# First stage of a two-layer graph-attention kernel: weights split earlier, the first tile's product in two parts

## Chip, core and metric

The kernel runs on one core of one Trainium2 chip. Its time is device microseconds (us) from start to end of the program. Five engines work side by side, each through its own list of instructions: TensorE (PE, with its weight loads shown as PEld), VectorE (DVE), ScalarE (ACT), GpSimd (POOL) and SyncE (SP), which here only issues transfers. They meet through semaphores.

## What is computed

Two pre-norm residual layers over 2048 nodes of 512 features with one 2048 x 2048 adjacency. What the change touches is the first norm and the first projection:

```python
h = jnp.maximum(_layernorm(x, axis=-1), 0.0)
x = x + _L0_gnn_ref(h, adj, L0_gnn_W_seq, L0_gnn_a1, L0_gnn_a2, L0_gnn_W_out, L0_gnn_b_out)
...
    seq = (x @ W_seq).reshape(N, H, DH)                # 16 heads of 32
    score1 = jnp.einsum('nhd,d->hn', seq, a1)
    score2 = jnp.einsum('nhd,d->hn', seq, a2)
    scores = score1[:, :, None] + score2[:, None, :]
    scores = jax.nn.leaky_relu(scores, negative_slope=ALPHA)
    scores = scores + (1.0 - adj)[None, :, :] * MASK_VAL
    attn = jax.nn.softmax(scores, axis=-1)
    hidden = jnp.einsum('hij,jhd->ihd', attn, seq).reshape(N, D_IN)
```

The second layer is a like attention with 8 heads, followed by four dense layers; both stay as they are.

## The kernel before

The program is a row of blocks: the first transform, the attention of layer 0, a middle transform, the attention of layer 1, and the dense layers. Only the first transform is touched. It goes through the 2048 nodes in 16 tiles of 128 and makes, for each tile, `h = relu(norm(x))`, the 512 value columns `h @ W`, and 32 score columns `h @ (W a)`. Beside that it turns the adjacency (16 transfers of 1 MB) into a byte mask.

Every product is made nearly exact in fp32r: both sides are split into a high part (cut by ScalarE on its way) and a low part, the remainder (VectorE: original minus high), and three products are added: high by high, high by low, low by high. `w_parts[0]` and `w_parts[1]` hold the two parts of the weights, in two halves `q` of 272 columns each: 256 value columns (`QF`) and 16 score columns. The weights' score columns are not loaded. They are made on TensorE as `wt` (W transposed) times `a_blk` (line 1023), land in PSUM bank 7, and are split from there (lines 848 and 937).

One tile's way: SP loads x (`load_x`), VectorE takes mean and variance (`stats_of`, lines 645 to 650), GpSimd the inverse root (line 797), VectorE normalizes (`normal`, line 880, gives `xn`), TensorE turns it (`turn`, line 979), ScalarE takes relu as the high part (`high`, line 806), VectorE the remainder (`low`, line 885), TensorE makes 24 matmuls (`product`, lines 683 to 686), and ScalarE copies scores and values out of PSUM (`take`, lines 811 and 813). `w_part(k)` (line 839) and `w_rest(k)` (line 926) split the k-th of four blocks of rows of W; each is one instruction on ScalarE and one on VectorE. `keep_warm` (line 657) are matmuls of the unit matrix whose result nobody reads.

The order on each engine is the order in which its function is written. All engines run a step loop `s = 1 .. 16`: TensorE turns tile `s` and then multiplies tile `s - 1`. What stands ahead of this loop is written out by hand, and that is where the change is. SP issues x0, x1, the two halves of W, x2, adjacency 0, x3, and then adjacency and x tiles in turn, each of which waits until its buffer (one of four) is read. ScalarE's own queue issues `a_blk` and `wt`. The first product waits for all of it: for the split score columns (`wa_low`), for all four remainders (`w_low`) and for `low_ready`.

Of the kernel before, what the change touches and what calls it, by code (L numbers as in the profile page):

```python
# [12 lines left out]
ACT = mybir.ActivationFunctionType  # L13
AX = mybir.AxisListType

P = 128
N = 2048
F = 512
NT = N // P
KT = F // P  # L20
# [11 lines left out]
WQ = F // 2 + S2  # L32
# [657 lines left out]
def first_transform(nc, tag, x_dram, adj_t, w_dram, wt_dram, a_dram, v, mask, e_col, w, wt, a_blk, w_parts, xs, adj, acc, e_row,  # L690
# [6 lines left out]
    QF = F // 2  # L697
# [52 lines left out]
    def out_banks(b):  # L750

        return ps[:, 2 + 2 * b:4 + 2 * b, :]

    with nc.Block() as block:

        @block.sync
        def _(sp):
            def load_x(t):
                if t >= 4:
                    sp.wait_ge(xn_ready, t - 3)  # L760
                sp.dma_start(xs[:, t % 4, :], x_dram[rows(t), :]).then_inc(x_loaded[t % 4], 16)

            def load_adj(u):
                if u >= 4:
                    wait_masked(sp, u - 4)
                sp.dma_start(adj[:, u % 4, :, :].rearrange("p a i -> p (a i)"), adj_t[u]).then_inc(adj_loaded[u % 4], 16)

            load_x(0)
            load_x(1)
            for k in range(2):  # L770
                sp.dma_start(w[:, 2 * k:2 * k + 2, :], w_dram[2 * P * k:2 * P * (k + 1), :].rearrange("(a p) f -> p a f", p=P)
                             ).then_inc(w_loaded[k], 16)
            load_x(2)
            load_adj(0)
            load_x(3)
            for u in range(1, NT):
                load_adj(u)
                if u + 3 < NT:
                    load_x(u + 3)
# [20 lines left out]
        @block.scalar  # L800
        def _(act):
            def high(t):
                act.wait_ge(turned, t + 1)
                if t >= 2:
                    act.wait_ge(summed, t - 1)
                act.activation(h_parts[0][:, t % 2, :, :], ps[:, t % 2, :].rearrange("p (k i) -> p k i", i=P),
                               ACT.Relu).then_inc(high_ready, 1)

            def take(t):
                act.wait_ge(summed, t + 1)  # L810
                act.activation(sc[:, t, :].rearrange("p (q h) -> p q h", q=2), out_banks(t % 2)[:, :, QF:WQ],
                               ACT.Copy).then_inc(s_out, 1)
                act.activation(vh[:, t, :, 0:D].rearrange("p (q h) d -> p q h d", q=2),
                               out_banks(t % 2)[:, :, 0:QF].rearrange("p q (h d) -> p q h d", d=D),
                               ACT.Copy).then_inc(v_out, 1)

            def to_mask(u):
                b, q = u // 4, u % 4
                act.wait_ge(adj_loaded[u % 4], 16 * (u // 4) + 16)
                act.activation(mask[:, 4 * q:4 * q + 4, block_of(b)], adj[:, u % 4, :, :], ACT.Copy,  # L820
                               scale=float(TWO8)).then_inc(masked, 1)

            def empty_rows(b):
                act.wait_ge(counted, b + 1)
                act.wait_ge(const, 7)
                act.activation(e_row[:, block_of(b)], ps[:, 6, :], ACT.Relu, bias=most[:, :],
                               scale=float(TWO8) / 2.0).then_inc(e_ready, 1)

            def take_rows(n):
                act.wait_ge(rows_turned, n + 1)  # L830
                act.activation(s_rows[:, rows(n)], ps[:, 7, rows(n)], ACT.Copy).then_inc(rows_out, 1)

            def take_row(n):
                act.wait_ge(row_spread, n + 1)
                act.activation(s1_first[:, rows(n, BL)], ps[:, 6, :], ACT.Copy).then_inc(row_out, 1)

            def w_part(k):
                act.wait_ge(w_loaded[k // 2], 16)
                act.activation(w_parts[0][:, k, :, 0:QF], w[:, k, :].rearrange("p (q f) -> p q f", q=2),
                               ACT.Copy).then_inc(w_high, 1)  # L840

            act.dma_start(a_blk[:, :, :], a_dram.rearrange("p (k c) -> p k c", c=SC)).then_inc(wa_loaded, 16)
            act.dma_start(wt[:, :, :], wt_dram.rearrange("(k p) f -> p k f", p=P)).then_inc(wa_loaded, 16)
            high(0)
            w_part(0)
            w_part(1)
            act.wait_ge(wa_summed, 1)
            act.activation(w_parts[0][:, :, :, QF:WQ], ps[:, 7, 0:KT * SC].rearrange("p (k q c) -> p k q c", q=2, c=S2),
                           ACT.Copy).then_inc(wa_high, 1)
            high(1)  # L850
            for k in range(2, KT):
                w_part(k)
            for s in range(1, NT + 1):
                if 2 <= s < NT:
                    high(s)
                for u in CONVERT.get(s, ()):
                    if u not in DVE_UNITS:
                        to_mask(u)
                if s >= 6 and s % GROUP == 2:
                    take_rows(s // GROUP - 1)  # L860
                    empty_rows(s // GROUP - 1)
                if s >= 7 and s % GROUP == 3:
                    take_row(s // GROUP - 1)
                if s == NT:
                    empty_rows(3)
                take(s - 1)
            take_rows(3)
            take_row(3)

        @block.vector  # L870
        def _(dve):
            def stats_of(t):
                dve.wait_ge(x_loaded[t % 4], 16 * (t // 4) + 16)
                layer_norm_stats(nc, dve, xs[:, t % 4, :], t % 2, stats, mv, var_eps, ln, t)

            def normal(t):
                dve.wait_ge(rstd_ready, t + 1)
                if t >= 2:
                    dve.wait_ge(turned, t - 1)
                nc.vector.tensor_scalar(xn[:, t % 2, :], xs[:, t % 4, :], mv[:, t % 2, 0:1], rstd[:, t % 2, :],  # L880
                                        ALU.subtract, ALU.mult).then_inc(xn_ready, 1)
# [42 lines left out]
            def w_rest(k):  # L924
# [3 lines left out]

            stats_of(0)
            normal(0)  # L930
            stats_of(1)
            normal(1)
            low(0)
            w_rest(0)
            w_rest(1)
            dve.wait_ge(wa_high, 1)
            nc.vector.tensor_tensor(w_parts[1][:, :, :, QF:WQ],
                                    ps[:, 7, 0:KT * SC].rearrange("p (k q c) -> p k q c", q=2, c=S2),
                                    w_parts[0][:, :, :, QF:WQ].bitcast(fp32), ALU.subtract).then_inc(wa_low, 1)
            low(1)  # L940
            for k in range(2, KT):
                w_rest(k)
            for s in range(1, NT + 1):
                if s + 1 < NT:
                    stats_of(s + 1)
                if 2 <= s < NT:
                    low(s)
                if s + 1 < NT:
                    normal(s + 1)
                for u in CONVERT.get(s, ()):  # L950
                    if u in DVE_UNITS:
                        to_mask(u)
                if s >= 5 and s % 4 == 1:
                    part_scores(s // 4 - 1)
                if s in (4, 8, 12, NT - 1):
                    join((s + 1) // 4 - 1)
                if s >= 6 and s % 4 >= 2:
                    fill(s // 4 - 1, s % 4 - 2)
# [14 lines left out]
        def _(pe):  # L973
            def turn(t):
# [4 lines left out]
                    last = nc.tensor.transpose(ps[:, t % 2, rows(kt)], xn[:, t % 2, rows(kt)], ident[:, :])  # L979
                last.then_inc(turned, 1)  # L980

            def product(t):
                if t == 0:
                    pe.wait_ge(wa_low, 1)
                    pe.wait_ge(w_low, KT)
                pe.wait_ge(low_ready, t + 1)
                if t >= 2:
                    pe.wait_ge(v_out, t - 1)
                    pe.wait_ge(s_out, t - 1)
                split_scored(nc, out_banks(t % 2), [(h_parts[0][:, t % 2, kt, :], h_parts[1][:, t % 2, kt, :])  # L990
                                                    for kt in range(KT)], w_parts).then_inc(summed, 1)
# [24 lines left out]
            keep_warm(nc, ps[:, 6, :], ident, 10)  # L1016
            pe.wait_ge(const, 6)
            turn(0)
            keep_warm(nc, ps[:, 6, :], ident, 4)
            pe.wait_ge(wa_loaded, 32)  # L1020
            for k in range(KT):
                for f in range(KT):
                    last = nc.tensor.matmul(ps[:, 7, SC * f:SC * f + SC], wt[:, k, rows(f)], a_blk[:, k, :],
                                            start=(k == 0 and f == 0), stop=(k == KT - 1 and f == KT - 1))
            last.then_inc(wa_summed, 1)
            turn(1)
            keep_warm(nc, ps[:, 6, :], ident, 12)
            for s in range(1, NT + 1):
                if 2 <= s < NT:
                    turn(s)  # L1030
                if s == NT:
                    count(3)
                product(s - 1)
                if s >= 5 and s % 4 == 1:
                    turn_rows(s // 4 - 1)
                    count(s // 4 - 1)
                if s >= 6 and s % 4 == 2:
                    spread(s // 4 - 1)
# [682 lines left out]
```

## Time and profile before

| what | us |
|---|---|
| median of 3 runs | 1099.45 |
| lowest, highest | 1099.19, 1102.37 |
| the profiled execution, device time | 1099.81 |
| its span | 1097.8 |
| TensorE busy | 1055.2 (96%) |
| VectorE busy | 939.4 (86%) |
| ScalarE busy | 801.8 (73%) |

The span is what the profile shows from the first to the last record, 2.0 us less than the device time of the same execution. All times inside a trace are counted from the span's start. A fp32 matmul appears as two records, one of fp32r or a turn as one. The views print the clock that TensorE was granted as a share of its full 2.4 GHz: 1.00 is that, 0.50 is 1.2 GHz. The 40 slices of the page show the first stage in the first three and a half of them; its chain that ended last covers only the last block, so the opening has to be read from the timeline.

### The profile page before, as it was taken

What the parts mean: (1) busy time and instruction counts of PE and PEld (TensorE: products, weight loads), DVE (VectorE), ACT (ScalarE), POOL (GpSimd) and SP (SyncE); (2) the same over time, 40 slices, a digit from 0 to 9 for tenths busy, and PEclk for the clock granted to TensorE, in tenths of its full rate; (3) what the DMA queues carried; (4) which work ended last, traced back from release to release, by engine and by line L of the source; (5) the groups of instructions that cost most, each with busy time, mean ns of one, the idle gap of its engine ahead of it and who ended that gap; (6) DMA issues with size and microseconds to landing.
All of it is one profiled execution on the core that took longest, in us unless ns stands there. A gap on an engine that the chain in (4) does not pass through costs nothing. (4 is left out here: it accounts for less than half of the span.)

```text
span 1097.8 us, 32163 instructions
## 1 busy us (share of the span) xinstructions
PE 1055.2 (96%) x14176; PEld 1024.4 (93%) x14176; DVE 939.4 (86%) x1116; ACT 801.8 (73%) x734; POOL 86.3 (8%) x108
## 2 busy tenths in 40 slices
PE   8998999999999999999799979999999999999797
PEld 8888999999999999999699979999999999999685
DVE  4867999999999999996887758898898898986666
ACT  3665999999999999992333359696786967862553
POOL 1100011111111111100022310000000000000000
PEclk8998999999999999999999999999999999999999
DMA  9844111111111111101222110010101101000412
GB/s 355 317 174 159 43 41 42 41 41 41 41 49 67 45 41 41 41 2 32 69 85 78 58 42 11 29 40 1 40 4 37 39 2 39 20 21 20 153 58 96
DMA packets 20799, 70.19 MB, mean 64 GB/s; under 512 B 1856, under 2 KB 2496, under 8 KB 15680
## 3 DMA queue, kind: packets, MB, share of 16 engines
q1 hardware_dynamic: 20000, 67.12, 16.9%
q8 instruction: 112, 1.84, 0.7%
q10 hardware_dynamic: 672, 1.11, 0.3%
q14 instruction: 15, 0.12, 0.0%
HBM read 59.64 MB, written 8.59 MB: 62 GB/s over the span
## 5 line engine op out<-in xcount | busy, mean ns | idle before, releaser
L624 PE MATMUL ps<-a0parts,a0t_buf 128*128 128x99 bf16 (+1 forms) x4096 | 402.2, 213 | 5.1 <-DVE sums L418 2.1
L269 ACT ACTIVATE a0t_buf<-s,a0shift 128x2048 int8<-128x2048 f32 x206 | 391.9, 1989 | 2.7 <-ACT a0shift L252 2.5
L624 PEld LDWEIGHTS ps<-a0parts,a0t_buf 128*128 128x128 fp8e4 x4096 | 379.1, 96 | 7.4 <-issue 7.4
L624 PE MATMUL ps<-a1parts,a1t_buf 128*128 128x195 bf16 x2048 | 362.0, 250 | 3.8 <-issue 3.8
L625 PE MATMUL ps<-a1parts,a1u_buf 128*128 128x195 bf16 x2048 | 362.0, 249 | 0.0
L625 PE MATMUL ps<-a0parts,a0u_buf 128*128 128x99 bf16 x3584 | 332.4, 207 | 0.0
L625 PEld LDWEIGHTS ps<-a0parts,a0u_buf 128*128 128x128 fp8e4 x3584 | 329.9, 96 | 0.0
L269 ACT ACTIVATE a1t_buf<-s,a1shift 128x1024 int8<-128x1024 f32 x253 | 264.7, 1135 | 1.3 <-ACT a1shift L255 1.2
L624 PEld LDWEIGHTS ps<-a1parts,a1t_buf 128*128 128x128 fp8e4 x2048 | 197.0, 96 | 4.1 <-issue 4.1
L625 PEld LDWEIGHTS ps<-a1parts,a1u_buf 128*128 128x128 fp8e4 x2048 | 196.8, 96 | 0.0
L385 DVE TENSOR_TENSOR a0t_buf<-a0t_buf,mask 128x2048 uint16<-128x2048 uint16 x128 | 155.3, 1214 | 1.6 <-ACT a0t_buf L269 0.6
L418 DVE TENSOR_REDUCE sums<-ps 128x264 f32<-128x792 f32 (+1 forms) x94 | 113.8, 1249 | 39.4 <-PE ps L625 39.2
L385 DVE TENSOR_TENSOR a1t_buf<-a1t_buf,mask 128x2048 uint16<-128x2048 uint16 x64 | 78.1, 1220 | 4.1 <-ACT a1t_buf L269 3.2
L399 DVE TENSOR_TENSOR a1u_buf<-a1t_buf,mask 128x2048 uint16<-128x2048 uint16 x64 | 78.3, 1224 | 1.9
L396 DVE TENSOR_SCALAR a0u_buf<-a0t_buf 128x2048 uint16<-128x2048 uint16 x112 | 77.5, 692 | 2.2
L625 PE MATMUL ps<-a0parts,mask 128*128 128x99 bf16 x512 | 70.9, 207 | 0.0
L243 ACT ACTIVATE sums<-sums 128x1024 f32<-128x1024 f32 (+1 forms) x8 | 8.1, 1007 | 79.2 <-DVE sums L464 79.2
L362 DVE TENSOR_SCALAR a0t_buf<-s,a0shift 128x2048 uint8<-128x2048 f32 x50 | 64.0, 1281 | 0.0
L625 PEld LDWEIGHTS ps<-a0parts,mask 128*128 128x128 fp8e4 x512 | 48.9, 95 | 0.0
L1467 ACT ACTIVATE p_o<-ps,s 128x512 f32<-128x512 f32 (+1 forms) x40 | 24.9, 687 | 24.6 <-PE ps L48 24.6
L657 PE MATMUL ps<-ident 128*128 128x128 f32 x244 | 35.6, 311 | 6.5 <-PEq L171 2.4
L657 PEld LDWEIGHTS ps<-ident 128*128 128x128 f32 x244 | 34.2, 226 | 7.2 <-issue 5.6
(191 smaller groups left out, 1348.1 us busy)
## 6 DMA issues: line engine op xcount, KB each, us to landing
s<-s_rows SPq DMA_DIRECT2D x22, 1024.0 KB, 4.8
t_adj<-in_adj_t SPq DMA_DIRECT2D x16, 1024.0 KB, 6.2
t_xs<-in_x SPq DMA_DIRECT2D x16, 256.0 KB, 3.9
m_xs<-in_x SPq DMA_DIRECT2D x16, 256.0 KB, 2.8
x<-m_xs SPq DMA_DIRECT2D x16, 256.0 KB, 2.0
mask<-x SPq DMA_DIRECT2D x4, 1024.0 KB, 9.4
out<-mask SPq DMA_DIRECT2D x8, 512.0 KB, 2.8
t_wt<-in_wt_seq ACTq DMA_DIRECT2D x1, 1024.0 KB, 7.8
```

Source lines behind the costliest of these rows:

```text
L243: act.activation(sums[:, its, D1 + 1:2 * D1], sums[:, its, 0:D], ACT.Exp).then_inc(exp_ready, 1)
L269: act.activation(t_buf[:, half, jt, :].bitcast(i8), s1[:, b, half * QN:(half + 1) * QN], ACT.Sign if mean is not None else ACT.Identity, b ...
L362: nc.vector.tensor_scalar(t_buf[:, half, jt, :], s1[:, b, half * QN:(half + 1) * QN], shift[:, 1, b, jt:jt + 1], *how).then_inc(done, 1)
L385: nc.vector.tensor_tensor(t, t, mk, ALU.bitwise_and).then_inc(t_ready, 1)
L396: nc.vector.tensor_scalar(words(u_buf[:, half, at:at + CH, :]), words(t_buf[:, half, jts, :]), 1, 0x4040, ALU.logical_shift_right, ALU.bit ...
L399: nc.vector.tensor_tensor(words(u_buf[:, half, at:at + CH, :]), words(t_buf[:, half, jts, :]), words(mask[:, jts, half * QN:(half + 1) * QN]),
L418: nc.vector.tensor_reduce(sums_of(b)[:, it:it + 4, :].rearrange("p k (m d) -> p k m d", m=2), psum[:, 4 * g * TW:4 * (g + 1) * TW].rearran ...
L624: nc.tensor.matmul(out_t, t_tile, t_values, start=(jt == 0 and first_in_bank), stop=False)
L625: last = nc.tensor.matmul(psum[:, it * TW + W3:it * TW + 2 * W3], others, moving(b, slice(other_values, other_values + 1)), start=False, s ...
L657: nc.tensor.matmul(to[:, 0:P], ident[:, :], ident[:, :], start=True, stop=True)
L1467: act.activation(to[:, h, :], ps[:, BANK[n][h], :], ACT.Relu, bias=bias).then_inc(high[n], 1)
```

## The change

All of it is in `first_transform`, in five edits.

SP and ScalarE queues: W is loaded ahead of x1, and `wt` leaves ScalarE's queue and goes on SP's between x1 and x2. ScalarE: the blocks of W are split around `high(0)`, ahead of the score columns. VectorE: the four `w_rest` go ahead of the norm of tile 1, and the norm's statistics of tile 2 ahead of the score columns' remainder. TensorE: ten warm-ups in place of four behind turn 0, then tile 0's product on its 256 value columns alone (`first_product(slice(0, QF))`), turn 1, the product `wt` by `a_blk`, three warm-ups in place of twelve, and tile 0's product on its 16 score columns. The copy `take` is cut in two, and since tile 0 now counts twice in `summed`, waits on it go up by one.

```diff
             load_x(0)
-            load_x(1)
             for k in range(2):
                 sp.dma_start(w[:, 2 * k:2 * k + 2, :], w_dram[2 * P * k:2 * P * (k + 1), :].rearrange("(a p) f -> p a f", p=P)
                              ).then_inc(w_loaded[k], 16)
+            load_x(1)
+            sp.dma_start(wt[:, :, :], wt_dram.rearrange("(k p) f -> p k f", p=P)).then_inc(wa_loaded, 16)
...
             def high(t):
                 act.wait_ge(turned, t + 1)
                 if t >= 2:
-                    act.wait_ge(summed, t - 1)
+                    act.wait_ge(summed, t)
...
-            def take(t):
-                act.wait_ge(summed, t + 1)
-                act.activation(sc[:, t, :].rearrange("p (q h) -> p q h", q=2), out_banks(t % 2)[:, :, QF:WQ],
-                               ACT.Copy).then_inc(s_out, 1)
+            def take_values(t):
+                act.wait_ge(summed, t + 2 if t else 1)
                 act.activation(vh[:, t, :, 0:D].rearrange("p (q h) d -> p q h d", q=2),
...
+            def take_scores(t):
+                act.wait_ge(summed, t + 2)
+                act.activation(sc[:, t, :].rearrange("p (q h) -> p q h", q=2), out_banks(t % 2)[:, :, QF:WQ],
+                               ACT.Copy).then_inc(s_out, 1)
...
             for s in range(1, NT + 1):
-                if s + 1 < NT:
+                if 2 < s + 1 < NT:
                     stats_of(s + 1)
...
+            def first_product(columns):
+                terms = ((0, 0), (0, 1), (1, 0))
+                for k in range(KT):
+                    if columns.start == 0:
+                        pe.wait_ge(w_low, k + 1)
+                    for n, (of_h, of_w) in enumerate(terms):
+                        for q in range(2):
+                            last = nc.tensor.matmul(out_banks(0)[:, q, columns], h_parts[of_h][:, 0, k, :],
+                                                    w_parts[of_w][:, k, q, columns], start=(k == 0 and n == 0),
+                                                    stop=(k == KT - 1 and n == 2))
+                last.then_inc(summed, 1)
+
             def product(t):
-                if t == 0:
-                    pe.wait_ge(wa_low, 1)
-                    pe.wait_ge(w_low, KT)
```

On TensorE, from the first warm-ups to the second tile's product, in before (`t_xn` is the normalized tile, `t_a_blk` and `t_wt` make the score columns, `t_w` are the split weights, `t_h` the split tile):

```order
L657 MATMUL ps<-ident 128x128 x10
L979 MATMUL ps<-ident,t_xn 128x128 x4
L657 MATMUL ps<-ident 128x128 x4
L1023 MATMUL ps<-t_a_blk,t_wt 128x32 x16
L979 MATMUL ps<-ident,t_xn 128x128 x4
L657 MATMUL ps<-ident 128x128 x12
```

Directly behind it stands the full product of tile 0, 24 matmuls of 272 columns, and then turn 2. The same place in the changed kernel:

```order
L657 MATMUL ps<-ident 128x128 x10
L986 MATMUL ps<-ident,t_xn 128x128 x4
L657 MATMUL ps<-ident 128x128 x10
L996 MATMUL ps<-t_w,t_h 128x256 x24
L986 MATMUL ps<-ident,t_xn 128x128 x4
L1042 MATMUL ps<-t_a_blk,t_wt 128x32 x16
L657 MATMUL ps<-ident 128x128 x3
L996 MATMUL ps<-t_w,t_h 128x16 x24
L986 MATMUL ps<-ident,t_xn 128x128 x4
```

The value columns of tile 0 now stand ahead of turn 1 and of the making of the score columns, and the last turn shown is already that of tile 2.

On ScalarE, from its first transfer to the first mask conversion, in before:

```order
L842 DMA t_a_blk<-in_a 128x128
L843 DMA t_wt<-in_wt_seq 128x4x512
L806 ACT_TABLE_LOAD
L806 ACTIVATE t_h<-ps 128x512 [waits t_turned]
L839 ACTIVATE t_w<-t_w 128x2x256 [waits t_w_loaded0] x2
L848 ACTIVATE t_w<-ps 128x8x16 [waits t_wa_summed]
L806 ACTIVATE t_h<-ps 128x512 [waits t_turned]
L839 ACTIVATE t_w<-t_w 128x2x256 [waits t_w_loaded1] x2
L820 ACTIVATE mask<-t_adj 128x4x512 [waits t_adj_loaded0]
```

and in the changed kernel:

```order
L846 DMA t_a_blk<-in_a 128x128
L843 ACT_TABLE_LOAD
L843 ACTIVATE t_w<-t_w 128x2x256 [waits t_w_loaded0] x2
L807 ACTIVATE t_h<-ps 128x512 [waits t_turned]
L843 ACTIVATE t_w<-t_w 128x2x256 [waits t_w_loaded1] x2
L807 ACTIVATE t_h<-ps 128x512 [waits t_turned]
L812 ACTIVATE v<-ps 128x16x32 [waits t_summed]
L855 ACTIVATE t_w<-ps 128x8x16 [waits t_wa_summed]
L824 ACTIVATE mask<-t_adj 128x4x512 [waits t_adj_loaded0]
```

The four cuts of W no longer stand behind the wait for the made score columns, and the copy of tile 0's values stands ahead of it.

## Rows read from the trace of the kernel before

**Rows 1.** The page, engines over the whole span: busy us, share, instructions.

```profile
PE 1055.2 (96%) x14176; PEld 1024.4 (93%) x14176; DVE 939.4 (86%) x1116; ACT 801.8 (73%) x734; POOL 86.3 (8%) x108
```

**Rows 2.** Timeline, TensorE: start us, us, engine, line, operation, out<-in, count [idle before].

```profile
6.29 0.63 PE L979 MATMUL ps<-ident,t_xn 128*128 128x128 f32 x4 [0.81 <-DVE t_xn L880]
6.75 1.06 PE L657 MATMUL ps<-ident 128*128 128x128 f32 x8
9.03 4.92 PE L1023 MATMUL ps<-t_a_blk,t_wt 128*128 128x32 f32 x32 [1.23 <-DMA t_wt<-in_wt_seq]
...
14.65 4.54 PE L657 MATMUL ps<-ident 128*128 128x128 f32 x24
18.95 0.37 PE L683 MATMUL ps<-t_w,t_h 128*128 128x272 f32 x1
...
22.04 0.60 PE L979 MATMUL ps<-ident,t_xn 128*128 128x128 f32 x4
22.39 0.37 PE L683 MATMUL ps<-t_w,t_h 128*128 128x272 f32 x1
```

**Rows 3.** Timeline, ScalarE.

```profile
6.95 0.60 ACT L806 ACTIVATE t_h<-ps 128x512 fp32r<-128x512 f32 x1 [4.00 <-PE ps L979]
9.34 1.15 ACT L839 ACTIVATE t_w<-t_w 128x512 fp32r<-128x512 f32 x2 [1.79 <-DMA t_w<-in_w_seq]
13.99 0.28 ACT L848 ACTIVATE t_w<-ps 128x128 fp32r<-128x128 f32 x1 [3.50 <-PE ps L1023]
```

**Rows 4.** Timeline, VectorE.

```profile
6.05 0.69 DVE L645 BATCH_NORM_STATS2 t_stats<-t_xs 128x6 f32<-128x512 f32 x1
...
7.93 0.55 DVE L880 TENSOR_SCALAR t_xn<-t_xs,t_mv,t_rstd 128x512 f32<-128x512 f32 x1 [0.67 <-POOL t_rstd L797]
8.39 0.69 DVE L885 SCALAR_TENSOR_TENSOR t_h<-ps,t_h 128x512 fp32r<-128x512 f32 x1
...
14.30 0.29 DVE L937 TENSOR_TENSOR t_w<-ps,t_w 128x128 fp32r<-128x128 f32 x1 [3.00 <-ACT t_w L848]
...
16.13 1.28 DVE L926 TENSOR_TENSOR t_w<-t_w 128x512 fp32r<-128x512 f32 x2
```

**Rows 5.** Windows: stretch, length, PE, PEld, DVE, ACT, POOL busy, PEclk, DMA share, GB/s.

```profile
11.00:12.00 1.00, 1.00 (x9) 1.00 (x9) 0.30 (x1) 0.00 (x0) 0.00 (x0) 0.69 0.96 401
18.00:19.00 1.00, 1.00 (x11) 1.00 (x9) 0.36 (x3) 0.33 (x1) 0.38 (x1) 0.89 1.02 420
72.00:73.00 1.00, 0.28 (x2) 0.23 (x3) 1.00 (x4) 0.00 (x0) 0.00 (x0) 0.91 0.00 0
76.00:77.00 1.00, 1.00 (x9) 1.00 (x9) 0.62 (x2) 1.00 (x2) 0.00 (x0) 0.88 0.00 0
89.00:90.00 1.00, 0.29 (x10) 0.20 (x6) 0.77 (x2) 0.14 (x1) 0.00 (x0) 0.95 0.00 0
96.00:97.00 1.00, 1.00 (x8) 1.00 (x7) 0.90 (x5) 1.00 (x2) 0.00 (x0) 0.64 0.37 63
```

**Rows 6.** The same view, for the rate of the transfers.

```profile
0.00:2.00 2.00, 0.45 (x2) 0.45 (x3) 0.00 (x0) 0.33 (x1) 1.22 (x9) 1.00 0.12 22
2.00:4.00 2.00, 2.00 (x11) 2.00 (x11) 0.30 (x1) 0.95 (x1) 0.28 (x3) 1.00 0.96 308
4.00:6.00 2.00, 1.47 (x11) 1.28 (x9) 1.13 (x4) 0.00 (x0) 0.57 (x1) 1.00 0.96 317
6.00:8.00 2.00, 1.52 (x12) 1.36 (x12) 1.15 (x5) 0.60 (x1) 0.55 (x1) 1.00 1.01 381
8.00:10.00 2.00, 0.97 (x9) 0.97 (x9) 1.07 (x2) 0.66 (x2) 0.00 (x0) 1.00 1.07 414
20.00:30.00 10.00, 10.00 (x83) 10.00 (x82) 5.71 (x13) 5.00 (x10) 1.10 (x2) 1.00 0.97 366
```

**Rows 7.** The page, transfers: out<-in, engine, count, KB each, median us to landing.

```profile
t_w<-in_w_seq SPq DMA_DIRECT2D x2, 512.0 KB, 8.1
```

**Rows 8.** Timeline, TensorE at the end of the first stage.

```profile
88.66 0.54 PE L1042 MATMUL ps<-t_one_hot,t_e_row 128*128 128x1 bf16 x16
```

More of the change, by code:

```diff
@@ L842, in _ @@
             act.dma_start(a_blk[:, :, :], a_dram.rearrange("p (k c) -> p k c", c=SC)).then_inc(wa_loaded, 16)
-            act.dma_start(wt[:, :, :], wt_dram.rearrange("(k p) f -> p k f", p=P)).then_inc(wa_loaded, 16)
-            high(0)
             w_part(0)
             w_part(1)
+            high(0)
+            w_part(2)
+            w_part(3)
+            high(1)
+            take_values(0)
             act.wait_ge(wa_summed, 1)
@@ L849, in _ @@
                            ACT.Copy).then_inc(wa_high, 1)
-            high(1)
-            for k in range(2, KT):
-                w_part(k)
             for s in range(1, NT + 1):
@@ L865, in _ @@
                     empty_rows(3)
-                take(s - 1)
+                take_scores(s - 1)
+                if s > 1:
+                    take_values(s - 1)
             take_rows(3)
@@ L930, in _ @@
             normal(0)
+            w_rest(0)
+            w_rest(1)
+            low(0)
+            w_rest(2)
+            w_rest(3)
             stats_of(1)
             normal(1)
-            low(0)
-            w_rest(0)
-            w_rest(1)
+            low(1)
+            stats_of(2)
             dve.wait_ge(wa_high, 1)
@@ L939, in _ @@
                                     w_parts[0][:, :, :, QF:WQ].bitcast(fp32), ALU.subtract).then_inc(wa_low, 1)
-            low(1)
-            for k in range(2, KT):
-                w_rest(k)
             for s in range(1, NT + 1):
-                if s + 1 < NT:
+                if 2 < s + 1 < NT:
                     stats_of(s + 1)
@@ L1018, in _ @@
             turn(0)
-            keep_warm(nc, ps[:, 6, :], ident, 4)
+            keep_warm(nc, ps[:, 6, :], ident, 10)
+            pe.wait_ge(low_ready, 1)
+            first_product(slice(0, QF))
+            turn(1)
             pe.wait_ge(wa_loaded, 32)
@@ L1025, in _ @@
             last.then_inc(wa_summed, 1)
[L1026 to L1029, printed above, removed]
+            keep_warm(nc, ps[:, 6, :], ident, 3)
+            pe.wait_ge(wa_low, 1)
+            first_product(slice(QF, WQ))
+            turn(2)
+            for s in range(2, NT + 1):
+                if 3 <= s < NT:
                     turn(s)
```

## Prediction

> **What bounds the kernel now.** The page first: TensorE is busy for 96% of the span [rows 1], and in the long attention stages nothing is touched. So only the first stage can move, and in it only what stands before the steady run of tiles. I read that opening on TensorE [rows 2]: warm-up matmuls, the turn of tile 0 at 6.29 us, four warm-ups, then from 9.03 the 16 score-column products (32 records, 4.92 us), which waited for `wt`. After them come turn 1, twelve warm-ups (24 records, 4.54 us) and, at 18.95, the first product. The second product starts at 22.39, and from there the stage runs tile by tile. I take the start of that second product as the mark, because behind it both kernels have the same order.
>
> Who is last at 18.95? The weights are split late: ScalarE cuts halves 0 and 1 at 9.34, when `w` lands, then waits for the score columns until 13.99 [rows 3]; VectorE finishes the last remainder at 16.13 + 1.28 = 17.4 [rows 4]. TensorE is then still in its warm-ups, at half speed. The granted clock explains that [rows 5]: it falls at about 11.3 (0.69 over 11 to 12) and comes back at about 18.1 (0.89 over 18 to 19). TensorE had been "busy" all the time, but with 32-column products. Two more stretches at half clock follow: about 72.8 to 76.2, behind a gap in the work, and about 89.9 to 96.7, behind one-column and single products. So they are 3.4 or 6.8 us long, and the long ones both begin in narrow matmuls.
>
> **The change, step by step, made against the profiled execution (1099.81 us; the median is 0.36 less).**
>
> Loads. `w` now follows one x tile instead of two, and `wt` no longer shares the engines with it from the other queue. Summing the rates of [rows 6], 0.04 MB have moved by 2 us, 0.66 by 4, 1.29 by 6, 2.06 by 8 and 2.88 by 10. In before, `w`'s first half landed at 9.34 after 0.52 + 0.52 MB of its own queue and about as much of the other, 2.2 MB in all, which the sum reaches at 8.4; so some 0.9 us lies between the last byte and the wait's end. Now 0.26 + 0.07 + 0.52 = 0.85 MB stand before it: 4.6 + 0.9 = 5.5 us; the second half at 1.38 MB, 7.1 us; x1 at 7.8; `wt` at 2.7 MB, 10.5 us. If the moved loads were no faster than in before (8.1 us from issue to landing, [rows 7]), `w` would land at 9.3: that is the other end.
>
> The Trainium skill, in "DMA: Bandwidth & Descriptors", section "Queues, rings and completion order", says that each DMA engine takes turns between the queues that have work. By it the half of `w` would have run at half rate beside `wt`, which agrees with `wt` and `w` landing together in [rows 2, 3]. By a rule of strict order between queues the gain in landing would be near nothing.
>
> Splits. ScalarE: two cuts (0.58 each) end at 6.65, high(0) stays at 6.95 (turn 0 doesn't move), cuts 2 and 3 run 7.45 to 8.6. VectorE: remainders 0 and 1 in 6.1 to 7.4 (0.64 each, [rows 4]), low(0) 7.6 to 8.25, remainders 2 and 3 to 9.5. Stats and normal of tile 1 move behind all that: from first to last they take 8.48 - 6.05 = 2.4, so xn(1) is there at 11.9.
>
> Values of tile 0. Warm-ups go from 4 to 10 (8 records to 20): 20 at 1.06/8 = 0.13 from 6.75 end at 9.35, which hides low(0). Then 24 products of 256 columns: the full product takes 22.04 - 18.95 = 3.09, times 256/272 is 2.9, to 12.2. The k-th remainder is always there in time, and xn(1) (11.9) too. Turn 1 takes 0.4 (22.04 to 22.39 shows 0.35): 12.6.
>
> Score columns. Full and half speed are both in the 32 records from 9.03: 2.25 us at full, 2.5 at half clock; with 32 records in all that is 0.11 each at full and 0.22 at half. At full clock they now last 3.5, to 16.1. Cut and remainder of the result lie between 13.95 and 14.59 in before, 0.65; the three warm-ups (6 x 0.13 = 0.8) take about as long: 16.9. ScalarE's values copy and high(1), and VectorE's low(1) and stats of tile 2, fit under the 3.5 us.
>
> Products of 16 columns, 24 of them: no row shows this shape. The nearest has the same 128 x 128 four-byte weights and 32 columns, 0.11: 2.6 us. The upper end is the full product's 0.126 (3.0); the lower end is 16 one-column products in 0.54 [rows 8], 0.034 each, 0.8, which have one-byte weights. I take 2.6. The Trainium skill, "TensorE: Matmul & The Clock Gate", section "LDWEIGHTS", gives the load of 128 columns as 128/1.2 = 107 ns: 2.6 us again by its figure, and it speaks against this edit, since splitting one product in two pays the 24 loads twice whatever the columns. xn(2) is ready meanwhile. Turn 2, 0.35: the second product starts at 19.8 instead of 22.39. **At full clock: -2.6 us.** What is late next is only TensorE's own row of work.
>
> The clock. Between 12.2 and 19.8 there is nothing wide but turn 1 and three warm-ups. In before, the same narrow series lost the clock 2.25 us after it began. A long stretch (6.8 us) costs half of its length where all of it is work: 3.4; a short one (3.4) costs 1.7. The wait for the remainder, some 0.3 us at most, is free. I take the long one, since both falls in narrow work were long: **-2.6 + 3.4 - 0.2 = +0.6.**
>
> Queues. SP issues `wt` ahead of x2 and the adjacency: 1 MB that moved in that time anyway, so adj(0) lands where it did, and ScalarE first wants it behind the score columns, not earlier than in before. From 20 to 30 us the DMA engines are 0.97 busy [rows 6], but no wait in the first 100 us is for an adjacency load. A start 2.6 us earlier uses slack, not path; price 0. The new wait of take_scores(0) for the second count has behind it only high(2), which needs that product too: 0. The moved mask conversion holds the SP queue's adj(4) no longer than xn(2) did.
>
> **The rivals.**
> - Short stretch: the clock falls only in the last narrow products and the second product brings it back: -2.6 + 1.7 = -0.9, 1098.9 on the profile's count. For it: the stretch at 72.8 ended as soon as wide work had run.
> - The clock stays: -2.6; with quick 16-column products another -1.8, so -4.4, 1095.0. For it: the value products directly before are wide. The Trainium skill, same page, Part 1, says "the default state is throttled, and activity releases the throttle", and here full-time narrow work did not count as enough in before (from 11.3 on), which speaks against it.
> - Slower: the clock falls early in the score columns and all 24 score products run at half speed. Then: value products end 12.2, turn 12.6, 2 us at full (18 records), 14 at 0.22 (3.1) to 17.7, 0.65 to 18.4, 24 x 0.22 = 5.3 to 23.7, turn 0.7, second product at 24.4, itself at half clock for most of its length (up to 1.7 more): +2.0 to +3.8, 1103.3 with +3.5. It decides once the fall comes before about 15 us and the return not before the second product is mostly done.
> - Late loads: if `w` lands at 7.5 or later instead of 5.5, high(0) waits behind the cuts on ScalarE, low(0) ends at 10.1 instead of 8.25, value products start 0.8 later and xn(1), behind four remainders, comes 1.4 to 2 later: +1.4 on top of +0.6, about 1101.8.
> - The gain is made but not carried: the half-clock stretches at 72.8 and 89.9 hit other work when everything stands earlier; each moves by at most its cost, 1.7 either way. This widens the range and is no case by itself.
>
> **How the numbers follow.** Forecast 0.42 (long stretch, +0.6 on 1099.81, less 0.36 for the median: 1100.0, own range 1098.5 to 1101.5); short stretch 0.19; clock stays 0.17; slower 0.13; late loads 0.09. About 0.3% (3.3 us) is what a measurement can tell here. Faster needs the clock to stay and the 16-column products to be quick, or luck with a later stretch: 0.13. Slower: 0.11, most of the fourth case. Same: 0.76. The range, 1096.0 to 1103.3, cuts the far ends of the third and fourth case.
>
> **What would show it.** In the new trace: first value product at 9.3 (later: loads); 24 products of 256 columns in 2.9; score columns from 12.6 in 3.5 to 5.5, with the clock at 0.50 somewhere in 14 to 22; 24 products of 16 columns in 2.6 or, at half clock, 5.2; second product (272 columns, tile 1) at 20 to 23.5 against 22.39. The same distance at the first attention product means that it was carried. The prediction is wrong if the second product starts before 19 or after 25, or if adjacency loads begin to be waited for.

## The result, and the profile after it

| | median us | lowest to highest | runs |
|---|---|---|---|
| before | 1097.49 | 1094.40 to 1102.42 | 20 |
| changed | 1100.41 | 1098.07 to 1103.43 | 20 |

The ratio of the two is 1.0029, with a 95% interval of 1.0017 to 1.0040: the change costs 3.2 us, 1.9 to 4.4. That is 0.29%, just inside the 3.3 us that the prediction called as much as a measurement can tell, and the time lies in the stated range. Two of the 17 executions of before that stand beside two of the experiments took 1166 and 1490 us at granted clocks of 0.84 and 0.65; medians, ratios and mean clocks below leave them out. The profiled execution of the changed kernel took 1102.06 us, with a span of 1099.6.

The opening on TensorE, from the timeline of the changed kernel (against [rows 2]):

```profile
6.29 0.63 PE L986 MATMUL ps<-ident,t_xn 128*128 128x128 f32 x4 [0.17 <-DVE t_xn L886]
6.76 2.40 PE L657 MATMUL ps<-ident 128*128 128x128 f32 x20
8.91 3.07 PE L996 MATMUL ps<-t_w,t_h 128*128 128x256 f32 x24
12.19 0.66 PE L986 MATMUL ps<-ident,t_xn 128*128 128x128 f32 x4 [0.21 <-DVE t_xn L886]
12.68 3.69 PE L1042 MATMUL ps<-t_a_blk,t_wt 128*128 128x32 f32 x32
16.18 1.63 PE L657 MATMUL ps<-ident 128*128 128x128 f32 x6
17.46 5.27 PE L996 MATMUL ps<-t_w,t_h 128*128 128x16 f32 x24
22.58 1.11 PE L986 MATMUL ps<-ident,t_xn 128*128 128x128 f32 x4
23.35 0.57 PE L683 MATMUL ps<-t_w,t_h 128*128 128x272 f32 x1
...
27.81 0.60 PE L986 MATMUL ps<-ident,t_xn 128*128 128x128 f32 x4
```

Read it beside the steps of the prediction. Value products of tile 0 start at 8.91 (forecast 9.35), turn 1 at 12.19 (12.2), the making of the score columns at 12.68 (12.6). The first product of before stood at 18.95, so by here 10 us seem won. Then 24 products of 16 columns take 5.27 us, about as long as the full product would at half clock (24 of its products, 0.23 us apart there, are 5.4), and the second tile's product starts at 23.35, 0.96 later than in before. Turn 3 comes at 27.81, where [rows 2]'s kernel has it at 25.50: 2.3 later. I use that second mark from here on too, the end of the second tile's product, because it also counts what the clock does inside the product.

The other engines do their work as early as was forecast. ScalarE, then VectorE, of the changed kernel, timeline:

```profile
5.07 1.15 ACT L843 ACTIVATE t_w<-t_w 128x512 fp32r<-128x512 f32 x2 [2.62 <-DMA t_w<-in_w_seq]
6.96 0.60 ACT L807 ACTIVATE t_h<-ps 128x512 fp32r<-128x512 f32 x1 [0.74 <-PE ps L986]
7.84 1.15 ACT L843 ACTIVATE t_w<-t_w 128x512 fp32r<-128x512 f32 x2 [0.28 <-DMA t_w<-in_w_seq]
```

```profile
7.59 0.69 DVE L891 SCALAR_TENSOR_TENSOR t_h<-ps,t_h 128x512 fp32r<-128x512 f32 x1 [0.24 <-ACT t_h L807]
8.50 1.29 DVE L932 TENSOR_TENSOR t_w<-t_w 128x512 fp32r<-128x512 f32 x2 [0.22 <-ACT t_w L843]
...
16.72 0.29 DVE L947 TENSOR_TENSOR t_w<-ps,t_w 128x128 fp32r<-128x128 f32 x1 [1.40 <-ACT t_w L855]
```

W's first half lands at 5.07 (9.34 in [rows 3]), its second at 7.84, and its last remainder is done at 9.8 (17.4 in [rows 4]). Nothing on TensorE waits for either. The page's row of the load, to be read beside [rows 7]:

```profile
t_w<-in_w_seq SPq DMA_DIRECT2D x2, 512.0 KB, 5.0
```

The clock, windows of the changed kernel (columns as in [rows 5]):

```profile
15.00:16.00 1.00, 1.00 (x12) 1.00 (x10) 0.29 (x2) 0.00 (x0) 0.55 (x1) 1.00 1.00 418
16.00:17.00 1.00, 1.00 (x8) 1.00 (x8) 0.28 (x2) 0.59 (x2) 0.00 (x0) 0.59 1.01 389
...
25.00:26.00 1.00, 1.00 (x7) 1.00 (x6) 1.00 (x3) 1.00 (x1) 0.00 (x0) 0.50 0.63 262
26.00:27.00 1.00, 1.00 (x8) 1.00 (x8) 0.45 (x3) 0.13 (x1) 0.29 (x1) 0.79 0.51 133
```

From about 16.2 to 26.4, 10.2 us, TensorE is busy all the time, at 1.2 GHz, and it does its warm-ups, all 24 narrow products, turn 2 and a little over half of the second tile's product at that speed. The first product of attention, in the changed kernel and in before:

```profile
100.70 0.25 PE L624 MATMUL ps<-a0parts,a0t_buf 128*128 128x198 bf16 x1
99.73 0.25 PE L624 MATMUL ps<-a0parts,a0t_buf 128*128 128x198 bf16 x1
```

So 0.97 us of the span's 1.8 are lost in the first stage. Of the 2.3 at turn 3, 1.3 have come back by there; beside that stands a short stretch at half clock at 72.8 [rows 5], which only before's trace has. Up to the first product of attention both traces have 17.1 us at half clock in all (10.2 + 6.8 in the changed kernel, 6.8 + 3.4 + 6.8 in before). The other 0.8 us come behind the first stage, where this execution of the changed kernel has two short stretches, at 644 and 1087, that the one of before has not.

### The profile page after: what moved, and what is told of

The parts are those of the page before. It is cut to its first block and busy times, and to the rows that moved or that the text cites. A ratio compares the mean times of both kernels' runs of the same rounds, so it can differ in the third digit from the quotient of the medians.

```text
span 1099.6 us, 32199 instructions
## 1 busy us (share of the span) xinstructions
PE 1060.7 (96%) x14194; PEld 1029.9 (94%) x14194; DVE 939.3 (85%) x1116; ACT 802.0 (73%) x734; POOL 86.4 (8%) x108
```

## Experiments

In this list "mark 2" is the start of the second tile's product and "mark 3" the turn behind it (22.39 and 25.50 in before, 23.35 and 27.81 in the change). Ratios are to the kernel before, with 95% intervals. Each group of experiments has its own runs of before beside it, so the ratios are what is to be compared. A difference between two ratios carries the width of both intervals.

### The load order alone

```diff
 (kernel before)
             load_x(0)
-            load_x(1)
             ... the two halves of w ...
+            load_x(1)
+            sp.dma_start(wt[:, :, :], wt_dram.rearrange("(k p) f -> p k f", p=P)).then_inc(wa_loaded, 16)
...
-            act.dma_start(wt[:, :, :], wt_dram.rearrange("(k p) f -> p k f", p=P)).then_inc(wa_loaded, 16)
```

> The kernel before with one part of the change alone: W is loaded ahead of x1 and wt goes behind x1 on SP's queue; the order of splits, products and warm-ups is that of before. Theory (the loss lies in the split product of tile 0 and the clock that it costs): the score-column products start when wt lands, about 10.3 us instead of 9.03, and everything behind moves by 0.6 to 1.2 us; second product at 23.0 to 23.6 against 22.39, time 0.5 to 1.2 us over before. Rival (the later loads are the loss): the whole 2.9 us, so 1100.4 where before is 1097.5.

Measured: 1101.85 us where before is 1096.75; ratio 1.0047 (1.0026 to 1.0069), 5.2 us slower (2.9 to 7.6). The theory's 0.5 to 1.2 missed low; the rival's 2.9 is the lower end of the interval. Its timeline on TensorE:

```profile
11.18 7.04 PE L1023 MATMUL ps<-t_a_blk,t_wt 128*128 128x32 f32 x32 [2.76 <-DMA t_wt<-in_wt_seq]
18.03 1.09 PE L979 MATMUL ps<-ident,t_xn 128*128 128x128 f32 x4
...
25.72 0.60 PE L979 MATMUL ps<-ident,t_xn 128*128 128x128 f32 x4
29.19 0.60 PE L979 MATMUL ps<-ident,t_xn 128*128 128x128 f32 x4
```

`wt` landed at 11.2, 2.1 later than in before and 0.7 later than I had worked out, and behind the wait of 2.76 us all 32 records ran at half clock: 7.04 us instead of 4.92. 2.1 of waiting and 2.1 of clock, less 0.6 by which the warm-ups behind them were shorter than in before, make mark 3 3.7 late (29.19). The clock fell at 11.0 here, still inside the wait, and stayed at half for 10.2 us. So the two load moves together are harmful by themselves in the order of before, because there `wt` is waited for. Whether that is also the loss of the whole change is asked further down.

### The same 24 products, wide instead of narrow

```diff
 (changed kernel)
             pe.wait_ge(wa_low, 1)
-            first_product(slice(QF, WQ))
+            pe.wait_ge(v_out, 1)
+            first_product(slice(0, WQ))
```

> The changed kernel, but tile 0's second part is made on all 272 columns again instead of on the 16 score columns: the same 24 weight loads, only wider products (the value columns are simply made twice). Theory (narrow products leave the clock at half): at half clock a 272-column product takes 0.227 us and a 16-column one 0.22, so the part lasts no longer than its 5.3 us, and the clock comes back inside it or right behind it; second product at 20.5 to 22.5 instead of 23.35 and at full clock, time 1.5 to 3 us below the changed kernel. Rival (it is only the added number of products): the part lasts as long or 0.4 us longer, time 0 to 0.4 us above the changed kernel.

Measured: 1097.03 us; ratio 1.0009 (0.9993 to 1.0024). The changed kernel is at 1.0029, so 17 times as many columns in that part make the program about 2.2 us faster. By the two intervals that is 0.1 to 4.3, only just clear of noise; the mean granted clock says it more sharply, 0.9908 over these 12 runs against 0.9870 over the 20 of the change. Timeline, then windows, of this kernel:

```profile
16.67 1.63 PE L657 MATMUL ps<-ident 128*128 128x128 f32 x6
17.95 3.83 PE L996 MATMUL ps<-t_w,t_h 128*128 128x272 f32 x24
21.62 0.60 PE L986 MATMUL ps<-ident,t_xn 128*128 128x128 f32 x4
25.07 0.60 PE L986 MATMUL ps<-ident,t_xn 128*128 128x128 f32 x4
```

```profile
15.00:16.00 1.00, 1.00 (x10) 1.00 (x10) 0.34 (x2) 0.00 (x0) 0.51 (x1) 0.91 1.02 426
...
18.00:19.00 1.00, 1.00 (x6) 1.00 (x6) 0.82 (x3) 0.97 (x1) 0.00 (x0) 0.50 1.02 426
19.00:20.00 1.00, 1.00 (x9) 1.00 (x9) 0.07 (x1) 0.00 (x0) 0.55 (x1) 0.89 0.92 371
```

The clock falls as in the change (15.8) but is back at 19.2, after 3.4 us, and mark 3 is at 25.07 instead of 27.81. The weight loads and the number of products are the same; only the columns differ. So what this run takes away of the loss is clock, and not the number of products.

### The narrow products taken away

```diff
 (changed kernel)
-            first_product(slice(QF, WQ))
+            ... two products of 16 columns, h high by w high, one for each half, start and stop in one ...
```

This kernel leaves out 22 of the 24 terms of tile 0's score columns, so its result is not the program's.

> The changed kernel with 2 of the 24 products of 16 columns; the score columns of tile 0 lack the other 22 terms. It prices that part. Theory: 22 products at 0.22 us fall away, 4.8 us in a profile like the last one, less the part of the second product that then meets the half clock in their place (up to 1.7): second product at 18.3 to 19.5, time 3 to 4.8 us below the changed kernel, 1095.6 to 1097.4. Rival (loads or something behind the first stage): less than 1 us below it.

Measured: 1095.86 us; ratio 0.9987 (0.9974 to 1.0001), 4.6 us below the changed kernel by the ratios. The second product starts at 18.19 and mark 3 is at 22.06; it does meet the half clock (16.5 to 19.9) for its first 1.7 us. So the 22 narrow products cost about 4.6 us, and without them the earlier loads and splits stand 1.4 us below before, which the interval doesn't tell from nothing. The 4.6 come apart with the clock: the mean over these 12 runs is 0.9903 against 0.9870, which at 0.7 us for each 0.001 (worked out further down) is some 2.3 us; the other 2.3 are what the 22 products take at full clock, 22 x 0.11 = 2.4.

### The product whole again

```diff
 (changed kernel)
             keep_warm(nc, ps[:, 6, :], ident, 10)
-            pe.wait_ge(low_ready, 1)
-            first_product(slice(0, QF))
-            turn(1)
             pe.wait_ge(wa_loaded, 32)
...
-            keep_warm(nc, ps[:, 6, :], ident, 3)
-            pe.wait_ge(wa_low, 1)
-            first_product(slice(QF, WQ))
+            turn(1)
+            keep_warm(nc, ps[:, 6, :], ident, 3)
+            pe.wait_ge(wa_low, 1)
+            pe.wait_ge(w_low, KT)
+            product(0)
```

ScalarE and VectorE take the score columns' split ahead of tile 1's parts, and the counts go back by one.

> The changed kernel with the split of the product undone: loads and splits of W early as in the change, ten warm-ups, then the score columns (wt by a_blk) from about 10.3, turn 1, three warm-ups, and tile 0's product whole, 272 columns. Theory: score columns 10.3 to 13.8 at full clock, first product at 14.6 to 16, second product at 18.1 to 20.5 against 22.39 of before and 23.35 of the change; time 2 to 4 us below before, 1093.5 to 1095.5. Rival (the early loads and splits bring nothing, since the clock takes it back wherever the narrow series stands): within 1 us of before.

Measured: 1098.72 us; ratio 1.0015 (1.0002 to 1.0029). A miss: 1.6 us over before, where 2 to 4 below was expected.

```profile
6.72 2.40 PE L657 MATMUL ps<-ident 128*128 128x128 f32 x20
11.16 5.67 PE L1037 MATMUL ps<-t_a_blk,t_wt 128*128 128x32 f32 x32 [2.04 <-DMA t_wt<-in_wt_seq]
16.64 1.09 PE L984 MATMUL ps<-ident,t_xn 128*128 128x128 f32 x4
```

Here too `wt` comes at 11.2, TensorE waits 2.04 us for it, and then most of the narrow series runs at half clock. Mark 3 is at 25.60, as in before (25.50). Splitting W early won nothing in the opening, since what ended last was now `wt`. The 1.6 us of the median don't show at that mark; the mean clock of these 12 runs (0.9889, before's beside them 0.9901) would account for about half, and the rest isn't located.

### `wt` back on ScalarE's queue

```diff
 (changed kernel)
             load_x(1)
-            sp.dma_start(wt[:, :, :], wt_dram.rearrange("(k p) f -> p k f", p=P)).then_inc(wa_loaded, 16)
...
+            act.dma_start(wt[:, :, :], wt_dram.rearrange("(k p) f -> p k f", p=P)).then_inc(wa_loaded, 16)
```

> The changed kernel with wt back on ScalarE's queue, ahead of everything as in before; all else as changed. It asks what the moved load is worth inside the change. Theory (in the changed kernel wt is not waited for, since 24 products stand ahead of its use; the queue move only makes W earlier): W shares the engines with wt, lands at about 7 instead of 5.1, tile 0's value products begin at 9.5 to 10.5 instead of 8.9, time 0 to 1.5 us over the changed kernel. Rival (the moved load is the loss, as the run with the loads alone suggests with its 5 us): 2 us or more below the changed kernel.

Measured: 1103.75 us where before is 1097.94; ratio 1.0061 (1.0037 to 1.0085), 3.5 us over the changed kernel (0.6 to 6.4 by the two intervals; 6 runs only). The sign is the theory's, the size twice its upper end, though the interval reaches into its 0 to 1.5.

```profile
9.57 1.68 PE L996 MATMUL ps<-t_w,t_h 128*128 128x256 f32 x12 [0.35 <-DVE t_h L891]
11.42 1.68 PE L996 MATMUL ps<-t_w,t_h 128*128 128x256 f32 x12 [0.17 <-DVE t_w L932]
14.36 0.66 PE L986 MATMUL ps<-ident,t_xn 128*128 128x128 f32 x4 [1.26 <-DVE t_xn L886]
```

W's first half lands at 6.96 and its second at 10.01, so the value products stop in the middle, and tile 1's norm, which stands behind the four remainders on VectorE, brings turn 1 to 14.36 instead of 12.19. The clock then stays at half from 16.3 for 13.7 us; mark 3 is at 31.63. So the moved load is not what makes the change slow: it is needed there. Moving `wt` saves 3.5 us in the new order; in the order of before the same move, together with W's ahead of x1, costs 5.2. No run has W's move alone.

### Early splits with the old loads, and fewer warm-ups

```diff
 (kernel before)
             high(0)
-            w_part(0)
-            w_part(1)
+            for k in range(KT):
+                w_part(k)
             act.wait_ge(wa_summed, 1)
...                                        (the same for w_rest on VectorE)
             turn(0)
-            keep_warm(nc, ps[:, 6, :], ident, 4)
+            keep_warm(nc, ps[:, 6, :], ident, 8)
...
             turn(1)
-            keep_warm(nc, ps[:, 6, :], ident, 12)
+            keep_warm(nc, ps[:, 6, :], ident, 2)
```

> The kernel before, its loads untouched (wt on ScalarE's own queue, landing at 9.0), with all four blocks of W split ahead of the wait for the score columns on ScalarE and VectorE, 8 warm-ups instead of 4 behind turn 0 and 2 instead of 12 behind turn 1; tile 0's product stays whole. Theory (early splits are worth something only where wt is early too, and twelve warm-ups covered late splits): score columns at 9.0, their split at 13 to 14.6, first product at 13.5 to 15.5 instead of 18.95, second product at 17.5 at full clock, or at 20.5 where the first product runs at half; time 1.5 to 4 us below before. Rival (the warm-ups are what brings the clock back, and the products then pay it): within 1 us of before.

Measured: 1095.28 us where before is 1097.94; ratio 0.9974 (0.9959 to 0.9989), 2.9 us faster than before (1.2 to 4.5) and about 6 faster than the change. This is the version that beats both.

```profile
6.77 1.95 PE L657 MATMUL ps<-ident 128*128 128x128 f32 x16
8.71 3.76 PE L1019 MATMUL ps<-t_a_blk,t_wt 128*128 128x32 f32 x32
12.31 0.63 PE L975 MATMUL ps<-ident,t_xn 128*128 128x128 f32 x4
12.78 0.61 PE L657 MATMUL ps<-ident 128*128 128x128 f32 x4
13.16 0.39 PE L683 MATMUL ps<-t_w,t_h 128*128 128x272 f32 x1
...
16.68 0.65 PE L975 MATMUL ps<-ident,t_xn 128*128 128x128 f32 x4 [0.25 <-DVE t_xn L878]
20.19 0.60 PE L975 MATMUL ps<-ident,t_xn 128*128 128x128 f32 x4
```

No wait ahead of the narrow series, wide warm-ups right before it, and the wide product of tile 0 at 13.16, right behind turn 1 and two warm-ups: in this trace the clock does not fall at all before 67.8. Mark 3 is at 20.19, 5.3 ahead of before. One trace doesn't make that the rule: the mean clock over the 12 runs is 0.9901 where before beside them has 0.9893, worth 0.6 us, so most of the 2.9 us are work that stands earlier and not clock.

### The early splits alone

```diff
 (kernel above)
-            keep_warm(nc, ps[:, 6, :], ident, 8)
+            keep_warm(nc, ps[:, 6, :], ident, 4)
...
-            keep_warm(nc, ps[:, 6, :], ident, 2)
+            keep_warm(nc, ps[:, 6, :], ident, 12)
```

> The kernel before with the early splits of W alone (all four blocks ahead of the wait for the score columns), warm-ups as in before: 4 and 12. It parts the two edits of the faster version. Theory (in before the twelve warm-ups end last, not the splits): W is split by 13, but the first product still waits for warm-ups that run from 14.7 to 19; second product at 22.3 as in before, time within 1 us of before. Rival (the late splits held the first product): second product at 20.5 or sooner, 2 us or more below before.

Measured: 1096.46 us where before is 1097.44; ratio 0.9993 (0.9978 to 1.0008): no difference.

```profile
9.21 4.85 PE L1019 MATMUL ps<-t_a_blk,t_wt 128*128 128x32 f32 x32 [1.08 <-DMA t_wt<-in_wt_seq]
...
14.75 4.62 PE L657 MATMUL ps<-ident 128*128 128x128 f32 x24
19.12 0.37 PE L683 MATMUL ps<-t_w,t_h 128*128 128x272 f32 x1
```

The splits are done early, and the product still stands at 19.12 behind the twelve warm-ups. In before the warm-ups end last; the splits end 1.5 us before them. So the splits alone win nothing. Fewer warm-ups alone were not run; by before's trace they could start the first product at most those 1.5 us earlier.

### Both kernels once more

The two kernels unchanged, for a second trace each.

> The kernel before, unchanged, for a second trace. Theory (where the half-clock stretches fall differs between executions of one kernel, and the time follows them): if the mean granted clock is 0.992 or more, the time is about 1095 and one of the stretches at 11.4 and 89.9 is gone or shorter; at 0.987 about 1100. Rival: the same stretches at the same places as in the first trace, whatever the time.

> The changed kernel, unchanged, for a second trace. Theory: its narrow stretch from 12.7 on is long enough that a half-clock stretch falls in it in every execution: one of 6.8 us or more begins between 13 and 19 and the second product starts between 22 and 25. Rival (the first trace was an unlucky one): no stretch or one of 3.4 us there, second product at 20 to 21.

Measured: before 1096.41 us (span 1093.9, clock 0.989), changed 1096.90 us (span 1094.6, clock 0.989). The changed kernel's second trace:

```profile
15.90 0.91 PE L657 MATMUL ps<-ident 128*128 128x128 f32 x6
16.76 3.93 PE L996 MATMUL ps<-t_w,t_h 128*128 128x16 f32 x24
20.54 1.11 PE L986 MATMUL ps<-ident,t_xn 128*128 128x128 f32 x4
21.31 0.57 PE L683 MATMUL ps<-t_w,t_h 128*128 128x272 f32 x1
...
26.11 0.60 PE L986 MATMUL ps<-ident,t_xn 128*128 128x128 f32 x4
```

```profile
17.00:18.00 1.00, 1.00 (x11) 1.00 (x11) 0.85 (x3) 1.00 (x1) 0.00 (x0) 1.00 0.99 399
18.00:19.00 1.00, 1.00 (x8) 1.00 (x8) 0.25 (x2) 0.18 (x1) 0.55 (x1) 0.64 1.02 422
```

The clock fell at 18.3 this time, 2.1 us later than in the first trace, and stayed low for 6.8 us instead of 10.2; mark 2 is at 21.31 and mark 3 at 26.11. The second trace of before has a stretch at 10.9 (6.8 us) and mark 3 at 25.43; the stretch at 72.8 of its first trace is missing, and the one at about 530 is twice as long. The first product of attention, in the changed kernel and in before, second traces:

```profile
99.01 0.25 PE L624 MATMUL ps<-a0parts,a0t_buf 128*128 128x198 bf16 x1
98.29 0.25 PE L624 MATMUL ps<-a0parts,a0t_buf 128*128 128x198 bf16 x1
```

Here, too, both have the same time at half clock up to that product (13.7 us), and the changed kernel is 0.72 us late. So the theory's place for the changed kernel held (between 13 and 19, 6.8 us or more), my 22 to 25 for mark 2 missed by 0.7, and of the two conditions set for before (0.992 or more, 0.987) neither came up. The rival for before, the same stretches each time, is out: they differ between executions of one kernel.

## Why the prediction was right, and where its size was off

The direction and the mechanism. The forecast case was a gain of 2.6 us on TensorE's row of work at full clock, and a long half-clock stretch that takes it back. Both are in the traces. No execution traced kept the full clock, but the -2.6 can be worked out: mark 3 less half of the stretch at half clock, which was all work, is 27.81 - 5.12 in the first trace and 26.11 - 3.42 in the second, 22.69 both times, 2.8 ahead of before's 25.50. In the second trace the sum comes out as written: 26.11 against 25.50, +0.6. In the first it is +2.3. And in both pairs of traces, where the first stage as a whole is as long at half clock in one kernel as in the other, the first product of attention is 0.97 and 0.72 late.

The forecast of the difference was too small all the same. Measured are +3.2 us (1.9 to 4.4) against +0.6, and 3.2 lies in what the prediction gave to its rival "slower" (+2.0 to +3.8, chance 0.13).

Point by point:

- Loads: W forecast at 5.5, came at 5.07; its second half 7.1, came at 7.84; `wt` 10.5, came at 11.2 (where it was waited for). The cost of putting `wt` later was rightly 0 in the change. In the two experiments that made it the last thing waited for I should have expected more than I did.
- Splits and value products: within 0.45 us at every mark from 6.29 to 12.68. The full-clock price of the score columns, 3.5, is 3.49 in the second trace (12.41 to 15.90, from their start to that of the warm-ups).
- Products of 16 columns: 0.11 each at full and 0.22 at half was taken from the 32-column rows. The first trace has all 24 at half clock, 5.27/24 = 0.22. The lower end of 0.034 falls. The prediction's warning that two parts pay the 24 weight loads twice was right: without 22 of them the kernel is 4.6 us faster. The Trainium skill's 107 ns for the load of 128 columns ("TensorE: Matmul & The Clock Gate", "LDWEIGHTS") agrees with the 0.11 us at full clock; at half clock the products stood 0.21 to 0.22 us apart.
- The clock term is the one that was mis-sized at mark 3. "A long stretch costs half of its length where all of it is work: 3.4" took the longest stretch of the trace of before as the longest there is. In the changed kernel it was 10.2 and 6.8 us, in its variant with `wt` on ScalarE's queue 13.7. With 10.2 the term is 5.1 and the sum +2.3 in place of +0.6, which is mark 3 of the first trace. Up to attention that trace gives most of it back, as said above.
- The base. The three times shown (median 1099.45) lay above the middle of the 20 (1097.49), so 1100.0 was near the measured 1100.41 partly by luck: the forecast difference was 0.6 us and the measured one is 3.2.

Why the difference between the medians is larger than in the second pair of traces (0.5 us): each run lists its mean granted clock, except the 20 of before in the table. Over the 60 runs of before beside the experiments it is 0.9897 on average, over the 20 of the change 0.9870. A straight line through time against clock falls by 0.71 us for each 0.001 in before and by 0.77 in the change. So 2.7 thousandths, which are 5.9 us more at half clock, go with 1.9 to 2.1 us, and at the same clock (0.990) the lines stand at 1097.1 and 1098.2, 1.1 apart. That 1.1 is what the forecast of +0.6 has to be compared with, since it put a long stretch into the opening of both kernels; it is uncertain by about 1 us either way, and the 0.97 and 0.72 of the two pairs of traces stand beside it. The other 2 us are half-clock time for which the forecast case had no term. The runs with the second part wide (0.9908) or nearly gone (0.9903) don't have it, so it goes with the narrow products. Where in the program it lies is not shown: in neither pair of traces does the changed kernel have more of it in the first stage than before has, and in the first pair its 6.8 us more lie behind that stage.

The rivals. "Clock stays" and "short stretch" didn't happen in either trace. "Slower" had its start condition too early (a fall before 15 us); the fall came at 16.2, and yet the narrow products ran wholly at half, because the return was late and not the fall early. "Late loads" fell. The last one, that stretches in later work come and go, is real: of the four traces of the two kernels only one has the stretch at 72.8.

## What to carry to other kernels

Here the 32- and 16-column matmuls kept TensorE busy in the profile, and its clock fell in them or within half a microsecond behind them in nine of the eleven traces; in one (the load order alone) it fell in the wait ahead of them, and in that of the fastest version it didn't fall there. So work that is moved ahead of such matmuls can be lost again to the clock, and a profile that shows TensorE busy doesn't tell; the granted clock does. Don't cut a wide product into a wide and a narrow part to fill a wait: the narrow part pays all weight loads again, and here it cost 4.6 us. The version that was faster kept the product whole, split the weights early and took out the warm-ups that then ended last, both at once. When a load is moved ahead of another, ask in which order the two are used: moving `wt` saved 3.5 us in one order, and in the other it cost 5.2 together with W's move.

## What the runs showed of the hardware

- At half clock products of 16 and of 272 columns take nearly the same time: 24 of 16 columns took 5.12 us from the first start to the turn behind them (17.46 to 22.58), 0.21 each, and the 272-column ones of tile 1 in the same stretch start 0.23 apart. At full clock the 272-column ones start 0.126 apart, and the 16-column ones, by an estimate from the second trace (24 from 16.76 to 20.54, the clock halved at 18.3), 0.11.
- Half-clock stretches were 3.4, 6.8, 10.2 or 13.7 us long and began at different places in two executions of one program (16.2 and 18.3). The times of the 20 runs of before in the table spread over 8 us, and over the runs that list it the mean granted clock follows: before has 0.994 at 1094.7 us and on average 0.987 at 1099.5.
- A 1 MB load that was queued behind 1.6 MB on the same queue landed 8.5 us after its issue (8.1 in the second trace); on a queue of its own beside them 7.8.
